# Tied attention: the work on the next four samples' tokens is issued one unit sooner

### Which function is being tuned?

```python
h = h + _L0_ffn_ref(_layernorm(h, axis=-1), ...)      # expert rows are added to h
h = h + _L1_attn_ref(_layernorm(h, axis=-1), L1_attn_weight)

def _L1_attn_ref(x, weight):                          # 16 heads of 16 features
    y = x.reshape(b, t, nh, hs).transpose(0, 2, 1, 3)
    scores = jnp.einsum('bhtk,bhsk->bhts', y, y) / math.sqrt(hs)
    attn = jax.nn.softmax(scores, axis=-1)
    o = jnp.einsum('bhts,bsc->bhtc', attn, x)         # the values are the whole x
    return o.transpose(0, 2, 1, 3).reshape(b, t, nh * c) @ weight
```

### What does the change do?

Each of five steps for the next quad is put one unit sooner; the gathers ahead of them and the transposes behind them stay where they are. `add_rows` goes from units 1 and 2 to 0 and 1, `ln_stats` from 2 and 3 to 1 and 2, `ln_shift` and `rstd` from 3 and 4 to 2 and 3, `norm_x` from 4 and 5 to 3 and 4.

```diff
@@ scalar, quad
-                    if nxt and u in (4, 5):
-                        norm_x(Q + 1, u - 4)
+                    if nxt and u in (3, 4):
+                        norm_x(Q + 1, u - 3)
@@ vector, quad
                     values(Q, u, 0)
+                    if nxt and u in (0, 1):
+                        add_rows(Q + 1, u)
                     if nxt and u in (1, 2):
-                        add_rows(Q + 1, u - 1)
+                        ln_stats(Q + 1, u - 1)
                     if nxt and u in (2, 3):
-                        ln_stats(Q + 1, u - 2)
-                    if nxt and u in (3, 4):
-                        ln_shift(Q + 1, u - 3)
+                        ln_shift(Q + 1, u - 2)
@@ gpsimd, quad
-                    if nxt and u in (3, 4):
-                        rstd(Q + 1, u - 3)
+                    if nxt and u in (2, 3):
+                        rstd(Q + 1, u - 2)
```

### What does the profiler show before the change?

The page is one execution under the profiler, slowest core; times in us unless marked ns, Lnnn a source line. Parts: engine busy times, 40 slices in busy tenths (PEclk is TensorE's granted clock), DMA queues, the critical chain, the costliest instruction groups (busy, mean ns, idle before and its releaser), DMA issues. The chain is left out here.

```text
span 1088.4 us, 22409 instructions
## 1 busy us (share of the span) xinstructions
PE 906.1 (83%) x7896; PEld 759.7 (70%) x7896; DVE 658.4 (60%) x1629; ACT 507.8 (47%) x1099; POOL 361.0 (33%) x365
## 2 busy tenths in 40 slices
PE   3996799999975439999917999999999999956767
PEld 2564677777765427888706999998989999953334
DVE  4425588888856711122115577777777776746867
ACT  2302466666642531111014646565655656446754
POOL 2100354454432866300025535435353534200000
PEclk9778899999975558999956999999999999977779
DMA  9400000000007116554100000000000000000002
GB/s 188 128 7 1 1 2 1 0 0 0 0 2 236 43 44 197 175 186 162 44 21 12 12 7 6 9 2 8 0 8 0 6 0 0 2 1 1 1 16 68
DMA packets 33526, 43.50 MB, mean 40 GB/s; under 512 B 9464, under 2 KB 27842, under 8 KB 33476
## 3 DMA queue, kind: packets, MB, share of 16 engines
q1 hardware_dynamic: 23808, 34.45, 10.6%
q0 software_dynamic: 8256, 8.34, 2.9%
q10 hardware_dynamic: 1412, 0.05, 0.1%
HBM read 34.14 MB, written 9.04 MB: 40 GB/s over the span
## 5 line engine op out<-in xcount | busy, mean ns | idle before, releaser
L1621 ACT ACTIVATE ta_o_hi<-ps 128x276 fp32r<-128x276 f32 x256 | 98.9, 403 | 145.3 <-PE ps L1547 145.3
L1564 PE MATMUL ps<-ta_o_hi,tied_w_hi 128*128 128x276 f32 x512 | 159.4, 311 | 0.0
L1768 DVE TENSOR_TENSOR ta_o_lo<-ps,ta_o_hi 128x276 fp32r<-128x276 f32 x256 | 105.1, 445 | 86.8 <-ACT ta_o_hi L1621 85.9
L1565 PE MATMUL ps<-ta_o_lo,tied_w_hi 128*128 128x276 f32 x512 | 148.5, 290 | 0.0
L1566 PE MATMUL ps<-ta_o_hi,tied_w_lo 128*128 128x276 f32 x512 | 148.3, 290 | 0.0
L1880 POOL TENSOR_TENSOR ta_e<-ta_e,ta_rc 69x552 f32<-69x552 f32 x64 | 71.0, 1109 | 162.6 <-DVE ta_rc L1754 162.5
L1564 PEld LDWEIGHTS ps<-ta_o_hi,tied_w_hi 128*128 128x128 f32 x512 | 97.2, 190 | 5.5 <-issue 3.9
L1565 PEld LDWEIGHTS ps<-ta_o_lo,tied_w_hi 128*128 128x128 f32 x512 | 97.3, 190 | 0.0
L1566 PEld LDWEIGHTS ps<-ta_o_hi,tied_w_lo 128*128 128x128 f32 x512 | 96.8, 189 | 0.0
L865 POOL TENSOR_TENSOR at_e<-at_e,at_rc 69x552 f32<-69x552 f32 x64 | 69.6, 1107 | 80.0 <-DVE at_rc L823 80.0
L1545 PE MATMUL ps<-ta_at_hi,ta_xhi 69*128 69x276 f32 x256 | 78.7, 307 | 5.5 <-DVE H L1774 3.8
(11 more groups left out here) (282 smaller groups left out, 2109.4 us busy)
## 6 DMA issues: line engine op xcount, KB each, us to landing
w<-in_L_ffn_W SPq DMA_DIRECT2D x16, 1024.0 KB, 8.0
ex_tied_w<-in_L_attn_weight POOLq DMA_DIRECT2D x4, 1024.0 KB, 10.1
img_hi<-in_x SPq DMA_DIRECT2D x4, 576.0 KB, 10.8
expert_rows<-zero SPq DMA_DIRECT2D x4, 552.0 KB
wide<-expert_rows SPq DMA_DIRECT2D x8, 276.0 KB
expert_outputs<-ex_y SPq DMA_DIRECT2D x8, 276.0 KB
img_lo<-in_x SPq DMA_DIRECT2D x2, 576.0 KB, 17.6
out<-H SPq DMA_DIRECT2D x8, 144.0 KB
```

What stands on the lines that cost most here:

```text
L1564: pe.matmul(o, w_hi, o_hi, start=(g == 0 and t == 0), stop=False)
L1565: pe.matmul(o, w_hi, o_lo, start=False, stop=False)
L1621: return act.activation(dst, src, ACT.Copy)
L1768: dve.tensor_tensor(ol[g % 2][:, :, c, o:o + NT], vb[:, j, 0:CW].rearrange("p (h t) -> p h t", h=4), oh[g % 2][:, :, c, o:o + NT], ALU.sub ...
```

### How long did it take before?

| | before |
|---|---|
| median of 3 runs | 1091.26 us (1089.53 to 1094.71) |
| profiled execution, its time | 1090.17 us |
| profiled execution, span | 1088.4 us |
| TensorE busy | 906.1 us (83%) |
| VectorE busy | 658.4 us (60%) |
| ScalarE busy | 507.8 us (47%) |
| GpSimd busy | 361.0 us (33%) |

### What happened to the run time?

Run time stayed within half a per cent, up by 0.33%.

The changed kernel takes 1095.64 us (median of 20 runs, 1093.2 to 1099.22) against 1092.28 us before (20 runs): a ratio of 1.0033, 95% interval 1.0024 to 1.0041, or 2.6 to 4.5 us more. The medians differ by 3.4 us; the ratio on record, which is not their quotient, comes to 3.6 us. That is slower, within the 0.5% that was forecast as the likeliest case and inside the range of 1087 to 1098 us.

A forecast was written before the change was run, and what follows sets the result against it. The prediction took TensorE to bound the kernel in the tied attention. About 0 us from the steady quads and a delay of about 2.5 us in quad 0 were summed to +2 us: 1093 us, between 1087 and 1098 us.

The forecast's parts named there:

- the likeliest case: Whole kernel: time within 0.5% of the kernel before, chance 0.74; faster by over 0.5% had 0.10, slower by over 0.5% 0.16.
- the steady quads: Tied attention, from quad 1 on: about 0 us expected from the moved steps, at best 2 us gained.
- normalised tokens: Tied attention: TensorE waits for them twice, 23.6 us in all, both ahead of quad 0, which the change leaves alone.
- the addition would outrun its gather: Quad 0, unit 0: rows would be added after 582.53 us, their gather's issue ending at 581.83 us; unit put back 1 us.
- the landing: Quad 0, expert rows: estimated to land 2 us after their gather ends its issue.
- The delay of VectorE: Quad 0: waiting, addition and statistics, the second pair's included, bring it to about 2.5 us.
- passed this delay on to TensorE: Quad 0: TensorE has little other work in these units, so VectorE's delay of about 2.5 us reaches it.
- lighter units 3 and 4: Steady quads, VectorE: might pull in a little of the 5.3 us wait for the values' low part, at best 2 us.

### Why was the prediction right, and where it was not?

The prediction said +2 us, all of it in quad 0, and about nothing from the steady quads; the kernel became 3.6 us slower (2.6 to 4.5). The main cause is the one it named. In the first of the eight quads the expert rows for the next quad are gathered only just before they are added, and one unit sooner they have not landed: VectorE, which never waited for a gather in this stage before, stood still for 1.95 us and 1.71 us in front of the two additions, and quad 0 became 3.53 us longer (41.88 to 45.41 us up to its unit 5). With quad 0 alone changed the kernel took 2.7 us more than before (1.0 to 4.4); with the change left whole and the two gathers issued sooner it took as long as before (a ratio of 0.9999, 0.9985 to 1.0013), and quad 0 was back at 41.87 us. How the wait became 3.5 us is not as the prediction had it, and there its number came near by luck.

- **The tokens were never what TensorE waited for.** The prediction argued that the steps that move end early enough in every steady quad, because TensorE waits for normalised tokens only ahead of quad 0. That held: this wait was 23.6 us before and 23.7 us after, twice each time. A step that nothing waits for gives nothing when it is done sooner.
- **Quad 0, the wait.** The prediction said that the addition would outrun its gather. That was right, and its size a little small: the landing was estimated at 2 us behind the gather's instruction and took 2.64 and 2.68 us. The delay of VectorE was put at 2.5 us by unit 2, and its low parts there began 2.94 us late.
- **Quad 0, what TensorE lost.** The prediction passed this delay on to TensorE, since it had little other work in these units, and gave the clock no term. Both were wrong. TensorE stood still in unit 1 for 2.2 us in all, but before it had stood still there for 1.3 us, and it began unit 2 only 0.65 us late. In unit 2 it first multiplies earlier results with the weight, so that it stood still for the late low part for just 0.24 us. But the granted clock of TensorE rose from 1.2 to 2.4 GHz at about 600 instead of 593 us, and up to there the matmuls of unit 2 followed each other 0.23 us apart, and not 0.13 us: about 2.5 of the 3.5 us by estimate. One term too large and one left out came near the measured loss together. In another execution, with quad 0 in its old order and without these waits, the clock rose some 3 us late and unit 2 took 1.28 us more. The two executions with the waits had the latest rise, 31.7 and 31.5 us after the first copy of turned tokens; the four without had 24.9 to 25.1 us three times and 27.9 us once. That the waits put the rise off is likely, and not shown apart from them.
- **The size of a landing.** The Trainium skill, "DMA: Bandwidth & Descriptors", section "Anatomy of one DMA — SWDGE (gpsimd) path", gives a fixed cost of about 2.0 us for a DMA issued by GpSimd. The trace agrees with it in order only: 2.64 and 2.68 us from the end of GpSimd's instruction to the start of the addition.
- **The steady quads.** Here the prediction failed. It gave them about 0 us, at best a gain of 2 us from lighter units 3 and 4. The gain exists and is small: TensorE's wait in unit 6 fell from 5.3 to 4.8 us in all. But the prediction looked only at the units that became lighter and not at the one that became full. VectorE's unit 1 now holds an addition (0.99 us) and statistics between its evictions, so that the low part of the attention, which TensorE needs at once in unit 2, came about 0.3 us late: unit 2 grew from 5.96 to 6.26 us, and the six quads from 288.70 to 290.00 us. With only the steady quads changed the kernel took 1.0 us more than before (-0.5 to 2.5), so in the time this part is not beyond doubt; in the traces the six quads are equally long in all three kernels with this order (290.00, 290.01 and 290.00 us), against 288.70 and 288.64 us in the two with the old one.
- **Why the same work was free before.** The addition and the statistics stood together in unit 2 before. That unit has a batch of scores on TensorE and is 5.96 us long, where unit 1 has 5.11 us. Before, the last eviction of unit 2 began at 738.89 us, when ScalarE's half of it had just ended (738.46 us and half of 0.79 us); in the changed kernel that of unit 1 began at 737.96 us, 0.8 us after ScalarE's half (736.79 us and half of 0.78 us). And in unit 3 TensorE first turns the results of the quad before and waits for VectorE to add them, so that it asked for the low part only at 741.63 us, 1.2 us after it was whole (739.64 + 0.78 us). With both additions moved on into unit 0, unit 2 was back at 5.96 us and unit 1 grew from 5.11 to 5.81 us: the wait went with the work. In that run a pair of additions ran beside GpSimd and took 1.9 instead of 0.9 us, without which, by estimate, unit 1 would not have grown.

### What carries over to other kernels?

Before a step of a pipeline is issued sooner, look at both of its ends: who waits for its result now (if nobody, nothing can be won), and what its own input arrives from in the first round, where the prefetch has had no lead. Moving the prefetch as well, into a stretch in which its engine stands still, took the whole loss of quad 0 away here. And on an engine that evicts for another one, ask of each slot how long it is and whether the consumer is strict behind it: the same 2.3 us of side work were free in a unit of 5.96 us whose consumer had other work first, and cost 0.3 us in the unit of 5.11 us ahead of it. Where a wait reaches TensorE, look at its granted clock behind it too: here TensorE was 0.65 us late after the waits, and the quad lost 3.5 us.

### What did the runs show of the hardware?

An addition of rows took longer where GpSimd worked beside it. In the changed kernel the pair in unit 0 of a middle quad took 1.90 us, where 0.90 us was usual before; on GpSimd ran, at that moment, the low part of the tokens, which itself took longer than the 1.30 us that it took in the middle quad of before:

```profile
730.68 1.55 POOL L1866 TENSOR_TENSOR ta_xlo<-ta_x,ta_xhi 69x512 fp32r<-69x512 f32 x1
```

Of the pair the first addition, which began 0.06 us ahead of GpSimd's instruction, took 0.47 us as usual; the second took 1.51 us and ended at 732.52 us, 0.29 us after GpSimd's. In quad 0 the same pair took 2.35 us before, and 2.37 us with the gathers sooner, with GpSimd busy; in the changed kernel it took 0.88 us while GpSimd stood still. The Trainium skill, "SBUF — State Buffer", section "Who interferes with whom", states that a VectorE instruction with two inputs in SBUF contends with a GpSimd instruction that reads SBUF. These rows agree with it. No run here took GpSimd's work away from beside an addition to prove it.

The clock of TensorE rose from 1.2 to 2.4 GHz at different times in quad 0, counted from the first copy of turned tokens: after 25.0 us before and 31.7 us in the changed kernel, 27.9 us with quad 0 put back, 31.5 us with quad 0 alone changed, 24.9 us with the gathers sooner and 25.1 us with both additions in unit 0 of the later quads. In the two latest TensorE had stood still for 1.93 and 2.24 us in unit 1, waiting for the low part of the attention. But the kernel before, quad 0 put back and the last one have the same instructions in quad 0, and one of them rose 2.9 us later than the other two.
